# Feed-forward conversions moved to ScalarE, input statistics split between two engines, and bf16 scratch copies of two weights dropped

### What is the reference?

```python
h   = layernorm(layernorm(x))                 # inner one outside the attention block
qkv = h @ qkv_w.T + qkv_b                     # reshaped to (B, 2048, 3, 1024)
w   = softmax(einsum('ncq,nck->nqk', q, k / sqrt(2048)))
x1  = x + (einsum('nqk,nck->ncq', w, v) @ proj_w.T + proj_b + layernorm(x))
z   = layernorm(x1)
h   = round_to_1_256(z @ w1 + b1)
h   = piecewise_linear_gelu(h)                # rounded to 1/256 again
out = x1 + round_to_1_256(h @ w2 + b2)
```

### Which lines change?

There are three parts. The first norm's statistics: the tile loads are issued by ScalarE instead of SyncE, the sum and the sum of squares are made by VectorE's reduce_sum, and ScalarE only squares, into one buffer. The weights: the casts of w1 and w2 to scratch are gone, and the later loads of w1b and w2b read the float32 inputs and cast on the way to SBUF. The feed-forward part: ScalarE's conversion of h becomes two instructions, and the last two conversions of an ft (to integer, and to yt) move from VectorE to ScalarE, between the conversion of the next ft and its gelu.

```diff
--- before.py
+++ after.py
@@ -95,8 +95,6 @@
     x16scr = nc.dram_tensor("x16scr", [T, D], BF16, kind="Internal").ap()
     qw16scr = nc.dram_tensor("qw16scr", [3 * D, D], BF16, kind="Internal").ap()
     pw16scr = nc.dram_tensor("pw16scr", [D, D], BF16, kind="Internal").ap()
-    w116scr = nc.dram_tensor("w116scr", [D, FF], BF16, kind="Internal").ap()
-    w216scr = nc.dram_tensor("w216scr", [FF, D], BF16, kind="Internal").ap()
     x1scr = nc.dram_tensor("x1scr", [T, D], F32, kind="Internal").ap()
     z2scr = nc.dram_tensor("z2scr", [T, D], BF16, kind="Internal").ap()
     rowscr = nc.dram_tensor("rowscr", [2, T], F32, kind="Internal").ap()
@@ -189,7 +187,7 @@
 
         sem_names = ["dXF0", "dXF1", "dW", "dWq", "dTRa", "dTRb", "dTRp",
                      "dTB0", "dTB1", "dTZ", "dCX0", "dCX1", "dCQ", "dCP",
-                     "dCW", "dCW2", "dCWS", "dZ20", "dZ21", "dX1S0", "dX1S1",
+                     "dCW", "dCW2", "dZ20", "dZ21", "dX1S0", "dX1S1",
                      "dX1L", "dOUT", "cPE", "cDV", "cAC", "cPL"]
         sems = {n: E(nc.semaphore(n)) for n in sem_names}
         cnt = {n: 0 for n in sem_names}
@@ -367,23 +365,29 @@
 
         ev = lambda f: emit("vector", f)
         tile_sq = [0] * NT
+        tile_rd = [0] * NT
+        tile_mu = [0] * NT
         for g in range(NT):
             buf = g % 2
             if g >= 2:
-                wait("sync", "cAC", tile_sq[g - 2])
-            vld = inc("sync", f"dXF{buf}", 16,
+                wait("scalar", "cAC", tile_sq[g - 2])
+                wait("scalar", "cDV", tile_rd[g - 2])
+            vld = inc("scalar", f"dXF{buf}", 16,
                       lambda s, g=g, buf=buf: s.dma_start(out=xst[buf][:], in_=xs[128 * g:128 * (g + 1), :]))
+            wait("vector", f"dXF{buf}", vld)
+            tile_mu[g] = inc("vector", "cDV", 1,
+                             lambda v_, g=g, buf=buf: v_.reduce_sum(out=ST["mu"][:, g:g + 1], in_=xst[buf][:], axis=AX.X))
             wait("scalar", f"dXF{buf}", vld)
-            inc("scalar", "cAC", 1,
-                lambda sc, g=g, buf=buf: sc.activation(out=x1t[g % 2][:], in_=xst[buf][:], func=AF.Identity,
-                                                       accum_out=ST["mu"][:, g:g + 1]))
-            sq_dst = sqscr if g % 2 == 0 else z2t[0]
+            if g >= 1:
+                wait("scalar", "cDV", tile_rd[g - 1])
             tile_sq[g] = inc("scalar", "cAC", 1,
-                             lambda sc, g=g, buf=buf, sq_dst=sq_dst: sc.activation(
-                                 out=sq_dst[:], in_=xst[buf][:], func=AF.Square,
-                                 accum_out=ST["ssq"][:, g:g + 1]))
-
-        wait("vector", "cAC", tile_sq[NT - 1])
+                             lambda sc, buf=buf: sc.activation(out=sqscr[:], in_=xst[buf][:], func=AF.Square))
+            wait("vector", "cAC", tile_sq[g])
+            tile_rd[g] = inc("vector", "cDV", 1,
+                             lambda v_, g=g: v_.reduce_sum(out=ST["ssq"][:, g:g + 1], in_=sqscr[:], axis=AX.X))
+
+        wait("vector", "cDV", tile_mu[NT - 1])
+        wait("vector", "cDV", tile_rd[NT - 1])
         vsync_op(lambda v_: v_.tensor_scalar(out=ST["tmpA"][:], in0=ST["mu"][:], scalar1=1.0 / 1024.0, scalar2=None, op0=ALU.mult))
         vsync_op(lambda v_: v_.tensor_scalar(out=ST["tmpB"][:], in0=ST["ssq"][:], scalar1=1.0 / 1024.0, scalar2=None, op0=ALU.mult))
         vsync_op(lambda v_: v_.tensor_tensor(out=ST["stx"][:], in0=ST["tmpA"][:], in1=ST["tmpA"][:], op=ALU.mult))
@@ -414,10 +418,6 @@
         wait("tensor", "dW", v_dW_all)
         ev(lambda v_: v_.tensor_copy(out=strm[:, 0:64:2], in_=ST["rs"][:]))
         v_strm = inc("vector", "cDV", 1, lambda v_: v_.tensor_copy(out=strm[:, 1:64:2], in_=ST["mun"][:]))
-
-        wait("gpsimd", "cPE", cnt["cPE"])
-        inc("gpsimd", "dCWS", 16, lambda g: g.dma_start(out=w116scr, in_=w1))
-        v_wcast = inc("gpsimd", "dCWS", 16, lambda g: g.dma_start(out=w216scr, in_=w2))
 
         v_SlastPE = [0, 0]
         v_projpe = [0, 0]
@@ -745,18 +745,17 @@
             vx1end[b] = (cnt["dX1S0"], cnt["dX1S1"])
 
         wait("gpsimd", "cPE", v_SlastPE[1])
-        wait("gpsimd", "dCWS", v_wcast)
         v_w1b = 0
         for j in range(ND):
             v_w1b = inc("gpsimd", "dCW", 16,
-                        lambda g, j=j: g.dma_start(out=w1b[:, j, :], in_=w116scr[128 * j:128 * (j + 1), :]))
+                        lambda g, j=j: g.dma_start(out=w1b[:, j, :], in_=w1[128 * j:128 * (j + 1), :]))
         wait("gpsimd", "cPE", v_projpe[1])
         v_w2b = 0
         for jj in range(8):
             v_w2b = inc("gpsimd", "dCW2", 16,
                         lambda g, jj=jj: g.dma_start(
                             out=w2b[:, 4 * jj:4 * (jj + 1), :],
-                            in_=w216scr[512 * jj:512 * (jj + 1), :].rearrange("(c p) n -> p c n", p=128)))
+                            in_=w2[512 * jj:512 * (jj + 1), :].rearrange("(c p) n -> p c n", p=128)))
 
         wait("sync", "cPE", v_projpe[1])
         wait("tensor", "dCW", v_w1b)
@@ -808,14 +807,18 @@
                     slot = ft % 3
                     off = 512 * slot
                     S_ = HS[ft % 2]
+                    Fv = S_["f"]
                     wait("scalar", "cPE", hv[ft])
                     wait_drain("scalar", ("chain", ft % 2))
                     vt0 = inc("scalar", "cAC", 1,
-                              lambda sc, off=off, ft=ft, S_=S_: sc.activation(
-                                  out=S_["i"][1][:], in_=pf[:, off:off + 512], func=AF.Identity,
+                              lambda sc, off=off, ft=ft, Fv=Fv: sc.activation(
+                                  out=Fv[0][:], in_=pf[:, off:off + 512], func=AF.Identity,
                                   bias=b1adj[:, ft:ft + 1], scale=256.0))
                     add_drain(("h", slot), "cAC", vt0)
-                    t0v[ft] = vt0
+                    wait("scalar", "cAC", vt0)
+                    t0v[ft] = inc("scalar", "cAC", 1,
+                                  lambda sc, S_=S_: sc.activation(out=S_["i"][1][:], in_=S_["f"][0][:],
+                                                                  func=AF.Identity))
 
                 def emit_stage1(ft):
                     S_ = HS[ft % 2]
@@ -858,19 +861,25 @@
                     dve3 = inc("vector", "cDV", 1,
                                lambda v_, Fv=Fv: v_.scalar_tensor_tensor(out=Fv[0][:], in0=Fv[4][:], scalar=256.0,
                                                                          in1=Fv[2][:], op0=ALU.mult, op1=ALU.add))
-                    wait("vector", "cDV", dve3)
-                    dvy1 = inc("vector", "cDV", 1,
-                               lambda v_, Iv=Iv, Fv=Fv: v_.tensor_copy(out=Iv[1][:], in_=Fv[0][:]))
-                    wait("vector", "cDV", dvy1)
-                    wait_drain("vector", ("ytr", ft))
-                    dvq = inc("vector", "cDV", 1,
-                              lambda v_, ft=ft, Iv=Iv: v_.tensor_scalar(out=yt[:, ft, :], in0=Iv[1][:],
-                                                                        scalar1=1.0, scalar2=None, op0=ALU.mult))
-                    fill[("yt", ft)] = dvq
-                    drain[("chain", ft % 2)] = [("cDV", dvq)]
+                    t3v[ft] = dve3
+
+                def emit_act2(ft):
+                    S_ = HS[ft % 2]
+                    Fv, Iv = S_["f"], S_["i"]
+                    wait("scalar", "cDV", t3v[ft])
+                    vy1 = inc("scalar", "cAC", 1,
+                              lambda sc, Iv=Iv, Fv=Fv: sc.activation(out=Iv[1][:], in_=Fv[0][:],
+                                                                     func=AF.Identity))
+                    wait("scalar", "cAC", vy1)
+                    wait_drain("scalar", ("ytr", ft))
+                    q = inc("scalar", "cAC", 1,
+                            lambda sc, ft=ft, Iv=Iv: sc.activation(out=yt[:, ft, :], in_=Iv[1][:],
+                                                                   func=AF.Identity))
+                    fill[("yt", ft)] = q
+                    drain[("chain", ft % 2)] = [("cAC", q)]
 
                 def w2_sl0_partial(ftw):
-                    wait("tensor", "cDV", fill[("yt", ftw)])
+                    wait("tensor", "cAC", fill[("yt", ftw)])
                     for tt in range(4):
                         off2 = 512 * (3 + tt)
                         if ftw == 0:
@@ -890,6 +899,8 @@
                         emit_t0(ft)
                     if ft >= 1:
                         emit_tail(ft - 1)
+                    if ft >= 1:
+                        emit_act2(ft - 1)
                     if ft < NF:
                         emit_stage1(ft)
                     if ft >= 5:
@@ -904,7 +915,7 @@
                     if sl == 1:
                         v_by_tt = [0, 0, 0, 0]
                         for ft in range(NF):
-                            wait("tensor", "cDV", fill[("yt", ft)])
```

(1 more changed line is left out.)

### Where does the old version spend its time?

One profiled execution on the slowest core, in us unless ns is written; L12 is line 12 of the kernel. 1 busy time (PEld: TensorE's weight loads), 2 busy tenths in 40 slices (PEclk: granted clock), 3 DMA queues, 4 the chain that ended last, 5 costly groups with the idle time before them and its releaser, 6 DMA issues.

```text
span 3916.0 us, 26975 instructions; the slowest of 8 cores (3896.6 to 3916.1 us)
## 1 busy us (share of the span) xinstructions
PE 2162.7 (55%) x8086; PEld 824.4 (21%) x8086; DVE 1501.6 (38%) x2948; ACT 688.1 (18%) x1193; POOL 29.0 (1%) x106
## 2 busy tenths in 40 slices
PE   2010078777759677725555465555555554655564
PEld 2000023333213233202122122122221221222221
DVE  0000022311423211325636636456366365364563
ACT  0010500011300011212202212122022022121220
POOL 0000000000000000010000000000000000000000
PEclk9965589878879887867878778688778787887786
DMA  9989621000460100370010110100200101101101
GB/s 109 129 113 121 176 41 22 1 0 22 169 111 2 20 1 1 132 247 19 11 65 1 30 46 0 49 27 0 67 9 17 59 1 36 40 1 48 33 0 59
DMA packets 193561, 199.02 MB, mean 51 GB/s; under 512 B 156422, under 2 KB 156550, under 8 KB 191370
## 3 DMA queue, kind: packets, MB, share of 16 engines
q1 hardware_dynamic: 170540, 105.03, 11.0%
q0 software_dynamic: 4448, 50.33, 8.9%
q10 hardware_dynamic: 18432, 41.95, 2.9%
HBM read 151.14 MB, written 75.50 MB: 58 GB/s over the span
## 4 chain that ended last, share of the span: by engine, by line
PE 38%; DVE 21%; ACT 11%; issue 10%; DMA 8%; another core or an unknown queue 7%; SPq 2%; DVEq 1%; ACTq 1%; POOL 1%; POOLq 0%
PE pf L802 10%; PE pf L914 6%; PE pf L485 6%; DMA ys<-fX 4%; PE pf L627 4%; PE pf L520 3%; PE pf L569 3%; ACT hs1f L845 2%; ACT hs0f L845 2%; DVE hs1i L826 2%; PE pf L880 2%; DVE hs0i L826 2%; DMA xst<-xs 1%; ACT hs0i L814 1%
## 5 line engine op out<-in xcount | busy, mean ns | idle before, releaser
L802 PE MATMUL pf<-z2cm,w1b 128*128 128x512 bf16 x2048 | 642.8, 472 | 721.5 <-ACT hs0i L814 387.4
L802 PEld LDWEIGHTS pf<-z2cm,w1b 128*128 128x128 bf16 x2048 | 213.5, 112 | 1133.1 <-issue 1016.1
L880 PE MATMUL pf<-w2b,yt 128*128 128x512 bf16 x1024 | 341.4, 467 | 143.8 <-DVE yt L867 143.8
L914 PE MATMUL pf<-w2b,yt 128*128 128x512 bf16 x1024 | 249.2, 405 | 113.6 <-DVE fY1I L939 113.6
L485 PE MATMUL pf<-W1q,xcm 128*128 128x512 bf16 x1024 | 236.4, 385 | 47.5 <-DVE xcm L466 47.5
L939 DVE CAST fY1I<-pf 128x512 int32<-128x512 f32 x64 | 44.3, 692 | 439.9 <-PE pf L923 256.3
L880 PEld LDWEIGHTS pf<-w2b,yt 128*128 128x128 bf16 x1024 | 116.2, 116 | 344.0 <-issue 278.1
L814 ACT ACTIVATE hs0i<-pf,st_b1adj 128x512 int32<-128x512 f32 x128 | 85.5, 668 | 560.5 <-DVE fX L944 503.1
L842 ACT ACTIVATE hs1f<-hs1i 128x512 f32<-128x512 int32 x128 | 80.6, 629 | 562.0 <-DVE hs1f L833 562.0
L666 PE MATMUL pf<-pwT,acm 128*128 128x512 bf16 x512 | 145.7, 436 | 60.2 <-DVE x1t L692 57.5
L842 ACT ACTIVATE hs0f<-hs0i 128x512 f32<-128x512 int32 x128 | 80.6, 629 | 537.9 <-DVE hs0f L833 537.9
(11 more groups left out here) (127 smaller groups left out, 2239.6 us busy)
## 6 DMA issues: line engine op xcount, KB each, us to landing
xst<-xs SPq DMA_DIRECT2D x64, 512.0 KB, 3.7
x1b<-x1scr SPq DMA_DIRECT2D x64, 512.0 KB, 3.9
x1scr<-x1t ACTq DMA_DIRECT2D x32, 512.0 KB, 3.6
ys<-fX ACTq DMA_DIRECT2D x64, 256.0 KB, 3.5
x16scr<-xs POOLq DMA_DIRECT2D x2, 4096.0 KB, 62.5
w116scr<-w POOLq DMA_DIRECT2D x1, 8192.0 KB, 82.1
w216scr<-w POOLq DMA_DIRECT2D x1, 8192.0 KB, 158.1
z2scr<-z2t ACTq DMA_DIRECT2D x32, 256.0 KB, 2.1
```

Of the source, the lines that this page charges most:

```text
L802: t.matmul(pf[:, off:off + 512], w1b[:, j, 128 * ft:128 * (ft + 1)], z2cm[:, j, :], start=(j == 0), stop=(j == ND - 1)))
L880: t.matmul(pf[:, off2:off2 + 512], yt[:, ftw, 128 * tt:128 * (tt + 1)], w2b[:, ftw, 0:512], start=(ftw == 0), stop=False))
L914: t.matmul(pf[:, off:off + 512], yt[:, ft, 128 * tt:128 * (tt + 1)], w2b[:, ft, 512:1024], start=(ft == 0), stop=False))
```

### How long did it take before?

| | |
|---|---|
| time, median of 3 | 3918.61 us (3917.45 to 3929.61) |
| the profiled execution | 3917.88 us, span 3916.0 us on its slowest core |
| spans of the eight cores | 3896.6 to 3916.1 us |
| granted TensorE clock, mean | 0.787 to 0.791 |
| busy: PE, DVE, ACT, POOL | 2162.7 us (55%), 1501.6 us (38%), 688.1 us (18%), 29.0 us (1%) |
| chain that ended last | PE 38%, DVE 21%, ACT 11%, issue 10%, DMA 8%, another core or an unknown queue 7% |
| GpSimd's DMA queue (q0) | 50.33 MB, 8.9% of the 16 DMA engines' span |
| HBM | 151.14 MB read, 75.50 MB written |

### Faster or slower?

Run time went down by 8.4%.

The changed kernel takes 3586.85 us (median of 10 runs, 3579.88 at the lowest) against 3917.42 us for the kernel before (median of 10). The ratio of the times is 0.9162, with a 95% interval of 0.9134 to 0.919.

The account below looks back on a forecast made before the run. The prediction held that no engine limits the feed-forward loop: VectorE and ScalarE release each other in a ring, 6.17 us an ft. Its terms, 3918 - 250 - 75 + 80, gave about 3673 us, range 3605 to 3750.

Parts of the forecast that it names:

- the feed-forward ring: Feed-forward loop: VectorE and ScalarE release each other; moving both conversions to ScalarE cuts the period from 6.17 to about 5.15 us.
- The feed-forward term: Feed-forward loop: with the period at about 5.15 us, 256 iterations save about 250 us.
- The start: First norm's statistics: without the casts, 32 tiles at 5 us take 160 us against 238, ending some 75 us sooner.
- a wait: Statistics loop: ScalarE issues the next load only behind the square, so a tile costs landing plus square, 5 us.
- The weight load: Before the feed-forward part: reading float32 and casting takes 110 to 160 us against 55, a loss put at 80 us.
- an analogy: Load of both weights: casting loads take between 110 and 160 us, as the casts to scratch did.
- The rival: Feed-forward: TensorE mostly at 1.2 GHz holds 6.2 us, statistics take 8 us a tile; 4020 us, chance of slower 0.04.
- the twelve matmuls of an iteration: Feed-forward loop: TensorE's twelve matmuls fit inside one ft of 6.17 us even at the lower clock.

### Why the forecast had the right sign and too small a size

The main cause of the outcome is the feed-forward ring. VectorE and ScalarE released each other in a closed circle, and two conversions (the gelu's result to integer, and from there to yt) stood in it that nobody in the circle waited for. With these out of the way an iteration took 5.05 us instead of 6.17, and the feed-forward part of the trace shrank from 2140.5 to 1862.8 us. With the feed-forward edit alone the kernel took 3654.6 us where the kernel before took 3930, 275 of the 331 us that the whole change brought. The forecast named this mechanism and it held. What it did not say, and a run showed, is that it did not matter on which engine the conversions ran. With all work left where it was, and only VectorE's order changed (the next tile's integer part ahead of the last two conversions of the one before), the kernel took 3658.8 us, 271 us less.

The other two parts differ in sign. With the weights part added to the feed-forward part, and the old statistics loop kept, the kernel took another 94 us less (3560.2 us, a single time). The new statistics loop takes back some 40 of these in the changed kernel, as the ratios to the kernel before have it (0.906 without it, 0.916 with it).

The Trainium skill (Perfetto Trace Analysis, Roofline) says that a kernel in which matmul and memory use are both low is bound by latency, by stalls and dependencies. The trace agrees: in the first 199 us of the feed-forward part of the kernel before, TensorE was busy for 115 us and the DMA engines moved 8 GB/s, and reordering alone took 7% off the time. The row gives the stretch, its us, busy us of TensorE, its weight load, VectorE, ScalarE and GpSimd, the clock, the DMA share and GB/s:

```profile
1776.00:1975.00 199.00, 114.94 (x380) 40.64 (x378) 130.09 (x252) 59.46 (x97) 0.00 (x0) 0.81 0.03 8
```

Point by point, with the steps of the forecast that failed:

- **The feed-forward term, 250 us forecast, 278 measured.** The mechanism was right, and the term was rounded down twice. The forecast had the gelu at 3.75 us after the first subtraction and the next subtraction 1.34 us behind it, 5.09 us, and then wrote 5.15; and 256 times the 1.02 us that this saves are 261 us, of which it wrote 250. The trace has 3.71 and 5.05 us, and 256 times 1.12 us would be 287. The measured 278 are a little less: in each of the eight chunks only 31 of the 32 iterations follow another, and the seven stretches from chunk to chunk (from the last iteration of one to the first of the next) did not shrink, 75.3 us on average against 74.6.
- **The start, 75 us forecast, 103 measured at the end of the statistics and 107 at the first QKV matmul.** The step that failed is a wait. It was forecast that ScalarE issues the next tile load only behind the square of the tile at hand, so that a tile costs a landing and a square, 5 us. The issue does not wait for the square to finish: it stands 0.13 us behind the start of a square that takes 1.06 us. A tile costs one landing, 3.8 us on average over the last 23; only the first six, beside the weight transposes, took 5 to 7 us. The 0.93 us that the square does not add make 28 us over 30 tiles, as much as the end of the statistics was missed by.
- **The weight load, 80 us lost forecast, 46 measured.** From the first issue to the first feed-forward matmul it took 57.1 us before and 102.7 us after. The step that failed is an analogy: the forecast took 110 to 160 us from the casts to DRAM, which took 160 us for the same 16.8 MB of bf16. The cast into SBUF took 102 us, at the same full share of the DMA engines.
- **That the new statistics loop has a price** follows from the forecast's own numbers (5 us a tile, against 3.0 us for the last 26 tiles before), though it did not say so, and it holds: with the casts gone and the old loop put back, the first QKV matmul came 42 us sooner. With a second load in flight in the new loop the statistics ended 24.5 us sooner, and the kernel took 3563.1 us. With the casts kept, the new loop alone made the kernel 50 us slower. What shortened the start is that 160 us of casts at a DMA share of 0.99 are gone: it came 147 us sooner when only the weights part was added.
- **The rival, TensorE at 1.2 GHz holding the period at 6.2 us**, did not occur. The mean granted clock over the span rose from between 0.787 and 0.791 on the eight cores to between 0.800 and 0.803, and the busy time of the h matmuls fell from 642.9 to 614.9 us. The forecast said that the twelve matmuls of an iteration fit inside even at the lower clock. Where the changed kernel's trace has them at that clock, eight took 3.52 us, so that twelve take a little over 5 us (an estimate). They fit into 6.17 us, but leave nothing free in 5.05.

All three terms erred the same way. Taken over the three stretches of the trace they were off by 28, 32 and 32 us, 92 together; between the medians it is 86 us, while the range reached only 68 us below the forecast. No one of the three would have taken the time out of the range.

The Trainium skill (DMA: Bandwidth & Descriptors, Issuing engines are not separate DMA queues) states that DMAs from different engines end up on the same 16 DMA engines and interleave. The trace with the new statistics loop and the casts together agrees: the second cast took 202.5 us instead of 158.7, and a tile load up to 140 us.

### What carries over to other kernels?

When two engines release each other in a ring, write down one period from the timeline and ask of every instruction who waits for it; what nobody in the ring waits for goes behind the next iteration's first link, and where it runs is second. Here a change of order alone brought as much as moving the work, so it is worth trying first. Casts in the background can cost the loads beside them more than they save later: here they delayed the start by some 147 us and saved 46 us at the weight load. A price taken from a neighbouring row (a cast to DRAM for a cast to SBUF) needs a range that says so, and errors of several terms can all have the same sign.

### What did the runs show of the hardware that had not been expected?

- A DMA that ScalarE issues behind an activation went out 0.12 to 0.13 us after that activation's start for 29 of the 30 loads issued behind a square, while the activation ran for 1.06 us. Where the issue waits for the square's semaphore instead, in the kernel with two loads in flight, it went out 1.23 and 1.25 us after the start (324.06 to 325.29 us, and 329.24 to 330.49). So in these loops ScalarE's program order alone did not hold a load back until the activation ahead of it had ended.
- The same amount of cast, 33.5 MB of float32 to 16.8 MB of bf16, took 160 us from DRAM to DRAM and 102 us from DRAM to SBUF, at a DMA share of about 1 in both; a plain load of 16.8 MB of bf16 took 55 us. The 160 us are not due to the six tile loads (3 MB) beside the casts: at the start of the program, with 1.9 MB of other DMAs beside them, the casts of x, qkv_w and proj_w, 16.8 MB of bf16 too, also took 160 us. Why a cast to DRAM takes so much longer than one to SBUF was not tried; the two differ in the number and shape of their DMAs as well.
